# Second edge pass of a graph kernel in gapless source order, with its programs written out

## The diff under test

The second pass now reads 784 tiles without gaps, in 832 pairs of a tile and a source window, still 208 groups of 4. A tile with edges of several windows stays in its buffer until its last pair; tables in registers say for each pair which tile, place and window it has, and SyncE hands buffers back by tile. The mask of a pair is one instruction per pair (key minus the window's offset) where it was one for four tiles. The programs of ScalarE, VectorE and TensorE are written out in place of loops. The ranking by source counts from running totals, without rounding to tiles, and builds the pair tables. Of the 782 scatters by source, 12 go to the end of GpSimd's prologue, 24 to the end of its part in the first pass, and 746 stay in the middle stage.

```diff
+LAG1 = 6
+EARLY, EARLIER = 36, 12
+PLACES_S, NEEDED_S, FREED_S = VT, FREED + DG, FREED + DG + GROUPS
...
+def scatter_by_source(pool, K, D, first, last):
+
+    for c in range(first, last):
+        pool.indirect_dma_start(out=D["slots_s"][:, :], out_offset=bass.IndirectOffsetOnAxis(ap=K["row_s"][:, c:c + 1], axis=0),
+                                in_=K["pays"][:, c, :], in_offset=None).then_inc(K["scattered"][2 + c % 2], 16)
...
@@ prologue: GpSimd, after the 782 scatters by destination
+            pool.wait_ge(q["paid_s"], 1)
+            pool.wait_ge(q["rows_s"], 1)
+            scatter_by_source(pool, K, D, 0, EARLIER)
...
@@ edges0: GpSimd, after its 784 gathers
+            scatter_by_source(pool, K, D, EARLIER, EARLY)
...
@@ middle: GpSimd
-            for c in range(EC):
-                pool.indirect_dma_start(out=D["slots_s"][:, :], out_offset=bass.IndirectOffsetOnAxis(ap=K["row_s"][:, c:c + 1], axis=0),
-                                        in_=K["pays"][:, c, :], in_offset=None).then_inc(K["scattered"][2 + c % 2], 16)
+            scatter_by_source(pool, K, D, EARLY, EC)
...
@@ edges1: SyncE, GpSimd, ScalarE
+            def tile_in(g, slot, turn):
+                sp.wait_ge(gathered[slot], 16 * G * (turn + 1))
+                sp.sem_inc(q["tiles_in"], 1)
+
+            def tile_out(g, slot, turn):
+                at = slice(FREED_S + g, FREED_S + g + 1) if isinstance(g, int) else ds(FREED_S + g, 1)
+                pairs = sp.value_load(regs[REG_SP:REG_SP + 1, at], min_val=1, max_val=GROUPS)
+                sp.wait_ge(q["sums"], pairs)
+                sp.sem_inc(q["freed"], 1)
+
+            sp.dma_start(slots[:, :, :], D["slots_s"][0:SLOTS_D, :].rearrange("(p t) f -> p t f", t=DT)).then_inc(q["loaded"], 16)
             sp.dma_start(K["pair_key"][:, :], D["pair_key"]).then_inc(q["pairs_in"], 16)
             sp.dma_start(K["pair_src"][:, :, 0], D["pair_src"]).then_inc(q["pairs_in"], 16)
             sp.wait_ge(q["pairs_in"], 32)
+            for_groups(sp, [(0, tile_in), (LAG1, tile_out)], R1, DG)
         @block.gpsimd
         def _(pool):
             pool.wait_ge(q["loaded"], 16)
-            gather_groups(pool, R1, q["sums"], gathered, [(rows, D["tab1"], slots, 0)])
+            for g in range(DG):
+                wait(pool, q["freed"], g - R1 + 1)
+                for j in range(G):
+                    pool.indirect_dma_start(out=rows[:, (g % R1) * G + j, :], out_offset=None, in_=D["tab1"][:, :],
+                                            in_offset=bass.IndirectOffsetOnAxis(ap=slots[:, G * g + j, 0:1].bitcast(I32), axis=0)).then_inc(gathered[g % R1], 16)
         @block.scalar
         def _(act):
             act.wait_ge(q["loaded"], 16)
-            act.wait_ge(q["cleared"], 1)
-
-            def scores(g, slot, turn):
-
+            act.wait_ge(q["cleared"], 2)
+
+            places = {}
+
+            def registers(g, slot):
+                needed = act.value_load(regs[REG_SP:REG_SP + 1, NEEDED_S + g:NEEDED_S + g + 1], min_val=1, max_val=DG)
+                places[g] = needed, load_registers(mybir.EngineType.Activation, REG_DVE, PLACES_S + G * g, G, R1 * G - 1)
+
+            def scores(g, slot):
+                needed, values = places.pop(g)
                 act.wait_ge(q["other_done"], g + 1)
-                act.wait_ge(gathered[slot], 16 * G * (turn + 1))
+                act.wait_ge(q["tiles_in"], needed)
                 wait(act, q["score_turned"], g - 1)
                 for j in range(G):
                     a = act.activation(score[:, slot % 2, j, :], other[:, slot % 2, j, :], ACT.Identity, scale=LOWEST,
-                                       bias=rows[:, slot, j, H + 1:H + 2])
+                                       bias=flat(rows[:, ds(values[j], 1), H + 1:H + 2]))
                 a.then_inc(q["score_done"], 1)
...
@@ edges1: ScalarE, stages written out
-            for_groups(act, [(0, scores), (1, exps), (3, scale_sums), (2, weights)], R1)
+            each_group([(0, scores), (1, exps), (3, scale_sums), (2, weights), (-1, registers)], GROUPS, R1)
...
@@ edges1: VectorE
+            words = {}
+
+            def load_words(g):
+                _, values = nc.values_load_multi_w_load_instructions(
+                    K["tile_win"][0:1, 1, G * g:G * (g + 1)], engines=[mybir.EngineType.DVE], min_val=0, max_val=256 * DT - 1,
+                    skip_runtime_bounds_check_because="the chip bounds the tiles and windows as it works them out")
+                return list(values)
+
+            def window(g, j):
+                word = words[g][j] if j >= 0 else words[g - 1][G - 1] if g else words[0][0]
+                return (word & 255).with_bounds(min_val=0, max_val=NW - 1)
+
+            def others(g, slot):
+
+                words[g] = load_words(g)
                 wait(v, q["score_done"], g - 1)
-                v.tensor_tensor(other[:, slot % 2, :, :], bcast_mid(K["iota"][:, 0:P], G),
-                                bcast_last(slots[:, ds(g * G, G), 1], P), ALU.not_equal).then_inc(q["other_done"], 1)
-
-            def maxima(g, slot, turn):
+                for j in range(G):
+                    tile = (words[g][j] >> 8).with_bounds(min_val=0, max_val=DT - 1)
+                    o = v.tensor_scalar(other[:, slot % 2, j, :], K["iota"][:, 0:P], slots[:, ds(tile, 1), 1],
+                                        offsets[:, G * g + j:G * g + j + 1], ALU.subtract, ALU.not_equal)
+                o.then_inc(q["other_done"], 1)
...
...
-                        windows[:] = load_windows_of(nc, K, 1, g, before=1)
+                        words.pop(g - 2, None)
                         v.wait_ge(q["scaled_done"], g + 1)
-                    last, this = (flat(acc[:, ds(windows[n], 1), :]) for n in (j, j + 1))
+                    last, this = (flat(acc[:, ds(window(g, n), 1), :]) for n in (j - 1, j))
                     wait(v, q["added"], G * g + j)
                     v.scalar_tensor_tensor(this, last, ratio[:, slot % 4, 0, j:j + 1], scaled[:, slot % 2, j, :], ALU.mult, ALU.add).then_inc(q["added"], 1)
                 return accumulate
-            for_groups(v, [(4, sum_of(0)), (1, maxima), (4, sum_of(1)), (-1, others), (4, sum_of(2)), (1, deviations), (4, sum_of(3)),
-                           (2, running_maxima)], R1)
+            each_group([(4, sum_of(0)), (1, maxima), (4, sum_of(1)), (-1, others), (4, sum_of(2)), (1, deviations), (4, sum_of(3)),
+                        (2, running_maxima)], GROUPS, R1)
         @block.tensor
         def _(pe):
             pe.wait_ge(q["changes"], 1)
...
@@ edges1: TensorE
+            def registers(g, slot):
+                places[g] = load_registers(mybir.EngineType.PE, REG_DVE, PLACES_S + G * g, G, R1 * G - 1)
...
                 for j in range(G):
-                    m = pe.matmul(p_u[:, z, j // 2, (j % 2) * HW:(j % 2) * HW + H + 1], prob[:, z, j, :], rows[:, slot, j, 0:H + 1], start=True, stop=True)
+                    m = pe.matmul(p_u[:, z, j // 2, (j % 2) * HW:(j % 2) * HW + H + 1], prob[:, z, j, :], flat(rows[:, ds(values[j], 1), 0:H + 1]), start=True, stop=True)
                 m.then_inc(q["sums"], 1)
 
-            for_groups(pe, [(1, turn_scores), (3, products), (2, turn_weights)], R1)
+            each_group([(1, turn_scores), (3, products), (2, turn_weights), (2, registers)], GROUPS, R1)
 
 
```

More of the change, by code:

```diff
@@ L369, in prologue @@
         zero = view(DT * PF)
-        zero_s = view(TILES * SF)
-        view(max(0, NW * H - DT * PF - TILES * SF))
+        zero_s = view(DT * SF)
+        view(max(0, NW * H - DT * PF - DT * SF))
         tmp_flat = flat_region[:, at_zero:at_zero + NW * H]
         tmp = tmp_flat.rearrange("p (w h) -> p w h", w=NW)
-        wini, keyi, keyi_s = (view(EC).bitcast(I32) for _ in range(3))
+        wini, keyi = (view(EC).bitcast(I32) for _ in range(2))
         hot_d = view(4 * COLS * BUCKETS // 2).bitcast(BF16).rearrange("p (z c) -> p z c", z=4)
@@ L398, in prologue @@
         hot_s = after_norm(4 * COLS * NW // 2).bitcast(BF16).rearrange("p (z c) -> p z c", z=4)
-        tcol_s, passed_s = (flat_x[0:NW, n * TP:(n + 1) * TP] for n in range(2))
+        tcol_s, passed_s = flat_x[:, 0:TP], flat_x[0:NW, TP:2 * TP]
+        of_pair_s, ints_s = flat_x[:, 2 * TP:3 * TP], flat_x[:, TP:2 * TP].bitcast(I32)
         assert 2 * TP <= late[0]
         bucket_s, slot_s = after_norm(EC), after_norm(EC)
+        assert 3 * TP <= late[0]
         oa = after_norm(2 * TYPES * SW).rearrange("p (z c) -> p z c", z=2)
         hT = after_norm(2 * P).rearrange("p (z c) -> p z c", z=2)
+        tlast_s, passed_os = after_norm(DG), after_norm(DG)[0:NW - 1, :]
         payd = K["slots"][:, 0:EC, :]
@@ L429, in prologue @@
         S_ = Ranking(s, K, "s", NW, hot_s, bucket_s, slot_s, [[bank[:, 4 + z, :]] for z in range(2)],
-                     bank[:, 4, :], bank[:, 5, 0:NW], [bank[:, 4 + z, :] for z in range(2)], True, after_norm)
```

(82 more changed lines are left out.)

50 lines of the change are left out of this document (27 added, 23 removed).

## The program it belongs to

```python
h = jnp.maximum(_layernorm(x, axis=-1), 0.0)
x = x + _L1_gnn_ref(h, edge_index, L1_gnn_high_atts, L1_gnn_diff_atts)
...
rows = adj_nei[0]      # src of the edges
cols = adj_nei[1]      # dst of the edges
x = jnp.tanh(features)
neighs = x[cols]
score = neighs @ high_atts[l] - ALPHA * (neighs @ diff_atts[l])
m = jax.ops.segment_max(score, rows, num_segments=n, indices_are_sorted=True)
e = jnp.exp(score - m[rows])
s = jax.ops.segment_sum(e, rows, num_segments=n, indices_are_sorted=True)
att = e / s[rows]
out = jax.ops.segment_sum(neighs * att[:, None], rows, num_segments=n, indices_are_sorted=True)
x = jnp.tanh(out)
```

## Where the time went without the edit

| | before |
|---|---|
| time, median of 3 runs | 11141.51 us (11133.5 to 11179.45) |
| time of the profiled execution | 11150.29 us |
| its span | 11148.5 us |
| TensorE busy | 5432.6 us (49%) |
| VectorE busy | 5029.7 us (45%) |
| ScalarE busy | 2414.7 us (22%) |
| GpSimd busy | 6194.8 us (56%) |
| mean granted clock | 0.689 of full speed |
| 782 scatters by source, first and last start | 3169.9 and 4236.7 us |
| first gather, and last running sum, of the second pass | 4785.0 and 6079.1 us |

### One profiled run, no edit

One profiled execution on the slowest core, in us unless ns is written; L12 is line 12 of the kernel. 1 busy time (PEld: TensorE's weight loads), 2 busy tenths in 40 slices (PEclk: granted clock), 3 DMA queues, 4 the chain that ended last, 5 costly groups with the idle time before them and its releaser, 6 DMA issues. The chain is left out here.

```text
span 11148.5 us, 139835 instructions
## 1 busy us (share of the span) xinstructions
PE 5432.6 (49%) x33091; PEld 4542.8 (41%) x33091; DVE 5029.7 (45%) x16175; ACT 2414.7 (22%) x7480; POOL 6194.8 (56%) x6393
## 2 busy tenths in 40 slices
PE   5333275666750005645555888884333333333333
PEld 3111165666730003334444688883333323332333
DVE  7333485444520006555556677774333333333333
ACT  0000011333310000245555577771000000000000
POOL 3666503554557771056664366664666566656665
PEclk8556587888975555867667999996555555555555
DMA  1000001111100000021112799992111111111111
GB/s 32 3 3 2 5 33 49 42 41 36 41 14 4 2 2 11 12 56 45 44 44 49 294 329 330 331 329 84 46 46 46 51 46 46 46 52 46 46 46 51
DMA packets 387377, 789.79 MB, mean 71 GB/s; under 512 B 162524, under 2 KB 199198, under 8 KB 386575
## 3 DMA queue, kind: packets, MB, share of 16 engines
q0 software_dynamic: 296832, 702.37, 21.4%
q1 hardware_dynamic: 89806, 81.61, 2.2%
q10 hardware_dynamic: 320, 0.80, 0.0%
HBM read 717.69 MB, written 66.66 MB: 70 GB/s over the span
## 5 line engine op out<-in xcount | busy, mean ns | idle before, releaser
L2050 POOL DMA_INDIRECT edge_rows<-tab,all_slots x2352 | 2219.2, 944 | 1326.6 <-issue 670.6
L2107 PE MATMUL edge_psum<-edge_rows,edge_onehot 128*128 x4992 | 1220.7, 422 | 2209.4 <-DVE edge_onehot L2077 1661.4
L2107 PEld LDWEIGHTS edge_psum<-edge_rows,edge_onehot 128*128 128x128 f32 x4992 | 1053.2, 312 | 2376.8 <-issue 2376.8
L2087 DVE TENSOR_TENSOR acc_acc<-acc_acc,edge_psum 128x128 f32 x2496 | 715.5, 287 | 2273.6 <-remote 613.1
L181 POOL DMA_INDIRECT edge_rows<-tab,edge_slots x832 | 815.6, 980 | 992.9 <-DMA edge_slots<-slots_s 547.3
L909 POOL DMA_INDIRECT all_x<-tab_src,all_slots x784 | 744.4, 949 | 1030.9 <-POOLq L93 456.3
L1855 PE MATMUL edge_p_m<-edge_rows,edge_onehot 128*128 128x128 f32 x9984 | 1172.3, 278 | 176.5 <-DVE edge_rows L1822 112.8
L1855 PEld LDWEIGHTS edge_p_m<-edge_rows,edge_onehot 128*128 128x128 f32 x9984 | 1133.6, 192 | 215.2 <-issue 180.6
L181 POOL DMA_INDIRECT edge_rows<-tab,acc_pair_src x832 | 839.5, 1009 | 673.1 <-remote 276.2
L1787 ACT ACTIVATE edge_rows<-edge_rows,edge_coef 128x128 f32<-128x128 f32 x3328 | 995.1, 387 | 346.2 <-DMA edge_rows<-tab,acc_pair_src 271.4
L523 POOL DMA_INDIRECT slots_d<-all_slots,pro_row_d x782 | 752.4, 962 | 570.6 <-DVE pro_row_d L634 334.6
(11 more groups left out here) (409 smaller groups left out, 10206.1 us busy)
## 6 DMA issues: line engine op xcount, KB each, us to landing
edge_rows<-tab,all_slots POOLq DMA_INDIRECT x2352
tab<-tab_o SPq DMA_DIRECT2D x50, 512.0 KB, 2.6
edge_rows<-tab,edge_slots POOLq DMA_INDIRECT x832
edge_rows<-tab,acc_pair_src POOLq DMA_INDIRECT x832
tab_src<-all_x SPq DMA_DIRECT2D x50, 260.0 KB, 2.1
all_x<-tab_src,all_slots POOLq DMA_INDIRECT x784
slots_d<-all_slots,pro_row_d POOLq DMA_INDIRECT x782
slots_s<-acc_pays,acc_row_s POOLq DMA_INDIRECT x782
```

The lines of the kernel that those rows point to most:

```text
L2050: pool.indirect_dma_start(out=rows[:, (g % R3) * G + j, :], out_offset=None, in_=D[f"tab3_{layer}"][:, :], in_offset=bass.IndirectOffsetOn ...
L2087: v.tensor_tensor(at, at, psum[:, slot % 2, j * P:(j + 1) * P], ALU.add).then_inc(q["added"], 1)
L2107: m = pe.matmul(psum[:, slot % 2, j * P:(j + 1) * P], onehot[:, slot % 2, j, :], flat(rows[:, ds(values[j], 1), :]), start=True, stop=True)
```

## Expected

The prediction took the loop through VectorE and ScalarE, not GpSimd, to pace the second pass. Its terms, +120 - 49 + 10, about 80 us, were shaded to 60, giving 11200 us, range 11000 to 11370.

## Timing with the edit

Run time stayed within half a per cent, up by 0.31%.

The changed kernel takes 11179.7 us (median; 11153.14 to 11205.68) against 11140.82 us for the kernel before, measured beside it: a ratio of 1.0031, 95% interval 1.0025 to 1.0038. It is slower by 39 us, clear of noise but inside half a per cent. The profiled execution took 11182.53 us and has a span of 11180.6 us, 32 us longer than that of before.

The account below looks back on a forecast made before the run.

Parts of the forecast that it names:

- The mask: Second edge pass, on the path through VectorE and ScalarE: the mask grows from 0.6 us to four instructions of 1.1 us.
- the loads: Second pass: words loaded before the masks, with window registers after the wait, add an estimated 0.4 us a group.
- The stalls: Second pass: 1.3 us a group, about 270 us, put down to loop jumps; 1.0 us a group estimated for straight code.
- the two terms: Second pass: smooth group of 5.8 us plus stall of 1.0 us, 6.8 us x 208 = 1414 us, 120 us more.
- The 48 gathers saved: Second pass, GpSimd: the saved gathers are off the path that sets the pace; pair groups stay 208.
- The moved scatters: Middle stage: 36 fewer at 1.36 us save 49 us; ends of prologue and first pass slow by perhaps 10 us.

## Looking back

### Why the prediction was right in its direction and half right in its reasons

- **Main cause.** The kernel is 0.35% slower by its medians (0.31% by the ratio of its runs) because the mask of a group, now one instruction per pair, sits on the loop through VectorE and ScalarE that sets the pace of the second pass. The mask holds VectorE 1.03 us where it held it 0.60, a smooth group is 5.29 us where it was 4.87, and the pass is 1343.0 us where it was 1298.7. With one mask per four tiles put back into the changed kernel, all else kept, the pass took 1303.0 us and the kernel 0.9996 of before. The other parts of the change are smaller and of both signs: a start of the pass 13 us longer, some 6 us for the new ranking, and about 10 us gained by moving scatters.
- **The mask was sized right, the loads were not.** The prediction had 1.1 us for four masks, and 0.4 us more for the words and window registers loaded beside them, an estimate with no row behind it: 5.8 us a group. The loads are done while VectorE still works, and the group is 5.29 us. That term was 0.5 us a group, about 106 us, too high.
- **The stalls were put down to the wrong thing.** The prediction held that some 1.3 us a group, 270 us in all, were jumps back in loops, and that straight code would stall for 1.0. The rest over a smooth group is 6.46 - 5.29 = 1.17 us after (the start of the pass included, as in the prediction), so the size was close, but the step is false. The stalls in front of the maxima were 185 us before. With the loops written out and nothing else changed, the pass took 1295.6 us instead of 1298.7, and VectorE waited 205 us at the maxima. The stalls come from GpSimd's gathers: with only the first 32 tiles gathered, the same written-out programs ran their groups in 5.29 us, waited 0 us at the maxima, and the pass took 1152.1 us.
- **Part of the mask's price came back as shorter waits.** With one mask per four tiles a smooth group was 0.46 us shorter, 96 us over 208, and the pass gained 40 to 48 us; waits at the maxima rose by 38. While gathers run, a faster loop of VectorE meets more or longer stalls: with the loops written out the median group fell from 5.06 to 4.83 us and the pass by 3 us. The sum of the prediction added the two terms as if they were independent, which put the pass at +120 us against the measured +44: 106 too much for the smooth group (0.51 x 208), 35 too little for the stalls (0.17 x 208).
- **The 48 gathers saved were rightly left out of the sum.** GpSimd waits for freed buffers, and with the mask put back as it was the gapless pass is no shorter than the one with 48 tiles more (1303 and 1299 us).
- **The moved scatters were undersized.** The prediction gave the middle stage 49 us for 36 scatters fewer; it gained 50. It gave 10 us for the places that they moved to, as if they had slack. The 24 at the end of the first pass cost 32 us (81.3 us from its last gather to the next stage, 49.4 before), a stretch in which VectorE waits 26.09 us at once, and the 12 in the prologue about 6. The new ranking costs the prologue about 6 us more, which the prediction had at nothing.
- **The sum.** Measured: +9 + 33 - 50 + 44 - 4 = +32 us by the traces, +39 by the medians. Predicted: +120 - 49 + 10 = 80, shaded to 60 for no stated reason. The range of 11000 to 11370 us held 11179.7, but that was in part luck: the pass was put 76 us too high, and the scatters and the prologue 31 us too low. The prediction gave slower by over 0.5% the largest chance, 0.44; the outcome is within 0.5%, to which it gave only 0.20.

### What to carry to other kernels

Before a saving on one engine is traded for longer work on another, find the loop of engines that sets the pace of a group: here 48 gathers of 832 were saved off that loop, and 0.42 us a group was added on it. A stall that recurs every so many groups invites a story about loops; undo the loop alone before building on it. Work moved out of a stage gains only if the place that it moves to is truly idle: 36 scatters fewer gained one stage 50 us, and cost the two ahead of it about 38. When a whole stage differs by 20 us between runs of the same code, measure the stretch around the edit instead: the cost of the 24 scatters stood within 0.2 us in five traces once it was read from the last gather on.

### What the runs showed of the hardware that was not expected

- While GpSimd issues indirect DMAs back to back, VectorE's waits for TensorE end late. Under scatters its starts after such waits lie 11.2 us apart (3600.56, 3611.76, 3622.96), with the DMA engines busy for 3% of the time, so the amount of data is not the reason. Under gathers the waits are 3 to 6 us and recur every few groups, about 190 us over a pass, and they are gone when the gathers are. In the trace before ScalarE shows the same: at the stall of VectorE that ends at 5356.17 it waited 5.55 us for TensorE, until 5355.40. What holds the release back (the completion itself, or its delivery) no run here shows.
- The stalls end in GpSimd's pauses. Of the 60 waits at the maxima over 1.5 us in the changed pass, 58 ended while GpSimd stood still, 1.3 to 1.8 us after the end of a gather; of the 37 in the pass before all did, 0.1 to 2.2 us after. In one of them the gather ended at 5359.97, VectorE went on at 5361.44, and GpSimd at 5361.84. As GpSimd was itself waiting for TensorE's count to free its buffers, this may be an effect as well as a cause. The 24 scatters wait for no such count: beside them VectorE waited 26.09 us and went on 4.7 us after the last.
- GpSimd's memsets slow another thing: VectorE's masks of 128x128 went from 343 to 475 ns on average beside memsets of 1.03 us, the longest to 1203 ns, and no wait at the maxima appeared. By the Trainium skill, page "SBUF — State Buffer", section "SBUF: two separate sides", VectorE and GpSimd share a pair of ports under an exclusive lock that one of them holds for a whole instruction, if VectorE's instruction runs in a mode that uses both pairs or reads two inputs beside a GpSimd instruction that reads. The longest mask grew by 0.86 us, less than one memset of 1.03 us, which agrees with such a lock; in which mode the masks ran no run here shows. It says nothing of TensorE's completions, and beside gathers the masks took 357 ns.
- Straight code was cheap here: with three programs of the pass written out, the pass changed by 3 us and the kernel took 0.9987 of before (0.9976 to 0.9998).
